# State-space stage: the sums over states ahead of the next half-round's preparation, and the convolution over two steps

## The reference, cut to the stage that the change touches

The whole program has two layers: a two-directional state-space block and a masked attention, then a retention block and a mixture of experts. Only the first of these four is touched.

## Time and profile before

| | |
|---|---|
| time, median of 3 runs | 2800.87 us (2800.44 to 2802.32) |
| profiled execution, its own time | 2804.8 us |
| span of the profiled execution | 2803.0 us |
| first and last scan of the stage (L1074, 128 of them) | 214.4 and 760.8 us |
| scans, 128 | 292.7 us busy, 44.5 us idle before them, 41.5 of it until `m_hc` |
| GpSimd products L1105, 128 | 300.2 us busy, 176.8 us idle before them, 143.0 of it until `m_y` |
| sums on TensorE L987, 512 | 276.4 us busy, 12.6 us idle before them |

### The profile page before, as it was taken

How to read it: one execution, slowest core, us unless ns; L and a number is a source line. 1 busy time by engine, 2 the same in 40 slices (tenths; PEclk the granted TensorE clock), 3 DMA queues, 4 the chain that set the end, 5 groups by cost and what they waited for, 6 DMA issues and landing times. The chain is left out here.

```text
span 2803.0 us, 38116 instructions
## 1 busy us (share of the span) xinstructions
PE 2211.9 (79%) x13669; PEld 1068.3 (38%) x13700; DVE 1827.8 (65%) x2280; ACT 1516.5 (54%) x2200; POOL 869.0 (31%) x689
## 2 busy tenths in 40 slices
PE   2437888888622999999999982599998688869998
PEld 1312333333200222222222221366665466646666
DVE  3518888888833888888888822776755599960111
ACT  2435454545200777777777782255554599963333
POOL 2216666666620000000000000333322388860000
PEclk8668999889955999999999995799999899989999
DMA  3223333333313111121121002000000300000000
GB/s 106 105 86 107 122 122 122 122 115 122 112 40 96 31 65 51 37 75 47 39 82 33 12 1 75 1 1 1 2 2 1 75 1 1 1 1 5 8 9 12
DMA packets 70971, 143.32 MB, mean 51 GB/s; under 512 B 28128, under 2 KB 37128, under 8 KB 67208
## 3 DMA queue, kind: packets, MB, share of 16 engines
q1 hardware_dynamic: 70792, 140.97, 15.4%
HBM read 122.51 MB, written 17.99 MB: 50 GB/s over the span
## 5 line engine op out<-in xcount | busy, mean ns | idle before, releaser
L680 ACT ACTIVATE b_probs<-b_score 128x512 f32<-128x512 f32 x1056 | 556.5, 603 | 333.2 <-PE b_score L619 319.1
L710 DVE TENSOR_REDUCE b_mpart<-b_small 128x2 f32<-128x1024 f32 x512 | 603.5, 1221 | 197.5 <-PE b_small L595 196.3
L1105 POOL TENSOR_TENSOR m_hc<-m_hs,m_crow 128x1024 f32<-128x1024 f32 x128 | 300.2, 2351 | 176.8 <-PE m_y L987 143.0
L619 PE MATMUL b_score<-b_q,b_k 77*128 77x512 bf16 x1024 | 319.8, 387 | 44.5 <-DMA b_qx<-b_mparts 40.6
L1074 DVE TENSOR_TENSOR_SCAN m_hs<-m_da,m_bb 128x1024 f32<-128x1024 f32 x128 | 292.7, 2287 | 44.5 <-POOL m_hc L1105 41.5
L987 PE MATMUL m_y<-m_hc,ident 128*128 128x512 f32 x512 | 276.4, 670 | 12.6 <-POOL m_hc L1105 12.5
L595 PE MATMUL b_small<-b_km,b_qm 50*128 50x512 bf16 x1024 | 208.5, 405 | 57.5 <-DMA b_qm<-q_mask 38.5
L1026 ACT ACTIVATE m_da<-m_dt,m_aneg 128x1024 f32<-128x1024 f32 x128 | 144.2, 1144 | 132.6 <-DVE m_hs L1074 131.9
L759 POOL CAST b_mparts<-b_mrow 33x128 bf16<-33x128 f32 x16 | 4.5, 283 | 612.6 <-DVE b_mrow L722 612.6
L595 PEld LDWEIGHTS b_small<-b_km,b_qm 50*128 50x128 bf16 x1024 | 49.3, 93 | 360.5 <-issue 245.2
L1683 PE MATMUL e_l<-phi,xn_T 128*128 128x256 f32 x512 | 129.9, 398 | 62.0 <-DVE e_e L1722 48.0
(11 more groups left out here) (280 smaller groups left out, 3699.3 us busy)
## 6 DMA issues: line engine op xcount, KB each, us to landing
m_crow<-bc_rows SPq DMA_DIRECT2D x128, 512.0 KB, 3.6
b_k<-k_parts SPq DMA_DIRECT2D x48, 192.0 KB
b_q<-q_parts SPq DMA_DIRECT2D x144, 64.0 KB
v_tiles<-a_vb SPq DMA_DIRECT2D x4, 2048.0 KB, 6.4
b_v<-v_tiles SPq DMA_DIRECT2D x2, 2048.0 KB, 10.9
xn_T<-v_tiles SPq DMA_DIRECT2D x2, 2048.0 KB, 8.3
q_parts<-a_spq SPq DMA_DIRECT2D x4, 768.0 KB, 3.9
k_parts<-a_spk SPq DMA_DIRECT2D x4, 768.0 KB, 5.3
```

Of the source, the lines that this page charges most:

```text
L619: mm = pe.matmul(out[:, :], kb[g][0:ROWS, j, t * P:(t + 1) * P], qb[g][0:ROWS, j, h * HALF:(h + 1) * HALF], start=True, stop=True)
L680: ac.activation(probs[:, m % 8, :], score[m % 3][:, :], ACT.Exp).then_inc(S["score_read"], 1)
L710: ve.tensor_reduce(mpart[:, s2, i:i + NT + 1:NT, h], src[:, :].rearrange("p (i n) -> p i n", i=2), AX.X, ALU.max).then_inc(S["small_read"], 1)
L1105: nc.gpsimd.tensor_tensor(hc[:, k % 2, :], hs[:, k % 2, :], c_row[:, k % RING, :], ALU.mult).then_inc(S["hc"], 1)
```

```diff
-            if n == 5:
-                if q:
-                    pe.wait_ge(S["dabs"], q)
-                if q >= 2:
-                    pe.wait_ge(S["ocp"], q - 1)
-                if q < 2:
-                    pe.wait_ge(S["wtap"], DC * (j + 1))
-                for h in range(2):
-                    for s in range(DC):
-                        lo, hi = h * HALF, (h + 1) * HALF
-                        if j == 0:
-                            lo = max(lo, s)
-                        else:
-                            hi = min(hi, L - s)
-                        by = -s if j == 0 else s
-                        mm = pe.matmul(z[:, lo:hi], w_tap[:, j, DC - 1 - s, :], K["h_T"][:, at + lo + by:at + hi + by],
-                                       start=(s == 0), stop=(s == DC - 1), skip_group_check=True)
-                mm.then_inc(S["xmm"], 1)
+            if n in (4, 5):
+                h = n - 4
+                if n == 4:
+                    if q:
+                        pe.wait_ge(S["dabs"], q)
+                    if q >= 2:
+                        pe.wait_ge(S["ocp"], q - 1)
+                    if q < 2:
+                        pe.wait_ge(S["wtap"], DC * (j + 1))
+                for s in range(DC):
+                    lo, hi = h * HALF, (h + 1) * HALF
+                    if j == 0:
+                        lo = max(lo, s)
+                    else:
+                        hi = min(hi, L - s)
+                    by = -s if j == 0 else s
+                    mm = pe.matmul(z[:, lo:hi], w_tap[:, j, DC - 1 - s, :], K["h_T"][:, at + lo + by:at + hi + by],
+                                   start=(s == 0), stop=(s == DC - 1), skip_group_check=True)
+                if n == 5:
+                    mm.then_inc(S["xmm"], 1)
...
                     if k + 2 < ROUND:
                         spread_b(k + 2)
+                    if n == 2 and q:
+                        sum_y(k - 2)
+                    if k and not (n == 1 and q):
+                        sum_y(k - 1)
                     if n == 3 and q:
                         project_out(q - 1)
                     if q + 1 < Q:
                         prepare_pe(pe, q + 1, n)
-                    if n == 2 and q:
-                        sum_y(k - 2)
-                    if k and not (n == 1 and q):
-                        sum_y(k - 1)
                 sum_y(ROUND - 1)
                 project_out(Q - 1)
```

## The result

The changed kernel takes 2788.06 us (median of 6 runs, 2786.37 to 2789.96) beside 2800.65 us for the kernel before in the same session: a ratio of 0.9951, 95% interval 0.9941 to 0.9962. That is 12.6 us less, with 10.6 to 16.5 us in the interval (2800.65 x 0.0038 and x 0.0059). In the two profiled executions the stage, from the start of its first scan to the start of its last, went from 546.4 us (214.37 to 760.78) to 531.8 us (214.32 to 746.14). Each stage time in this document is read from one profiled execution, and the two here lie 18.4 us apart (2804.8 and 2786.37 us) where the medians lie 12.6 us apart, so a difference of one or two us between stages may be no more than the scatter of single executions.

A forecast was written before the change was run, and what follows sets the result against it. The prediction took VectorE to set the pace, with the end decided at the step-size combination held by GpSimd; 2.1 us in each of seven half-rounds gives 15 us, 2800.9 - 15 = 2786 us, range 2777 to 2799.

The forecast's parts named there:

- The combination is held until GpSimd lets go: Step-size combination on VectorE: its 5.45 us row, ending 1.09 us behind the pair of GpSimd products, read as held by GpSimd.
- The chain through ScalarE starts 1.6 us later and lets the combination start later, without harm: ScalarE ahead of the step-size combination: chain starts some 1.6 us later, combination starts at about 476.8, not 475.47, ending near 478.7.
- The scan that stalled at step 8 comes 0.9 us earlier, though its spread does not: Scan at 457.08 on VectorE, waiting for GpSimd: estimated 0.9 us earlier, while its spread on TensorE cannot come forward.
- GpSimd's buffers come free about 2 us earlier in the later steps: Later steps: sums no longer stand behind a projection of 1.98 us, so GpSimd's buffers come free about 2 us earlier.
- 2.1 us per half-round, 15 us in all: End of the step-size combination: 2.1 us gained in each of seven half-rounds that prepare a next one, 15 us together.
- Splitting the convolution brings no spread forward: TensorE in the half-round's preparation: splitting the 7.02 us convolution cannot bring forward the spread for the scan at 457.08.
- TensorE is busy nearly without a break: TensorE from the projection of the half-round before to the spread for the scan at 457.08: claimed nearly no idle time.
- The way to the slower side: Later ScalarE chain keeps GpSimd's products before the combination: seven times 1.4 us, 2811 us; slower by over 0.2% given 0.13.

## Why the prediction was right

The prediction said 2786 us in a range of 2777 to 2799; the kernel took 2788.06 us, down from 2800.65 us.

**The main cause.** TensorE's new order frees GpSimd's buffers sooner. VectorE's step-size combination, a part of the preparation of the next half-round, is held until two GpSimd products that run beside it are through; these now end 1.61 us earlier (40.38 us behind the scan of step 4 before, 38.77 after), and the combination and the scan behind it come 1.61 us earlier as well. Of the 1.61 us, 0.86 are there at the scan of step 8, which no longer waits 0.95 us for GpSimd behind the convolution; most of the rest comes between the scans of steps 12 and 13, where the hold became shorter. With the order alone changed and the convolution whole, the kernel took 2788.67 us beside 2801.65 us, and the stage from first to last scan 532.9 us, where 546.4 us were before and 531.8 us are after. That the hold is real, and that through it GpSimd sets the end, is shown by lifting it: with one operand of the combination read from PSUM it took 1.20 us instead of 5.45 us at the same place beside the same two products, and the kernel before went from 2801.65 to 2785.91 us without any change of TensorE's order. With the hold lifted, the new order takes only 4.1 us from the stage instead of 14.6 us: the combination then waits for ScalarE, whose chain the new order starts later.

**The combination is held until GpSimd lets go** (read from a row of 5.45 us that ended 1.09 us behind the products): right. The distance of 1.09 us was the same before and after, and the length fell to 2.33 us. Ahead of the first half-round, where no GpSimd work runs beside it, the same instruction took 1.23 us. The Trainium skill, page "SBUF — State Buffer", section "Who interferes with whom", says that a VectorE instruction with two SBUF inputs contends with a GpSimd instruction that reads SBUF, and that one with at most one SBUF input, outside the two-port performance modes, does not. The runs agree: 5.45 us with both operands from SBUF, 1.20 us with one from PSUM.

**The chain through ScalarE starts 1.6 us later and lets the combination start later, without harm**: right. Counted from the scan of step 4, ScalarE's step came 29.28 us later before and 30.96 after, so 1.68 us later; the combination started 1.51 us later and still ended earlier. VectorE now stands 2.40 us in front of it for the logarithm.

**The scan that stalled at step 8 comes 0.9 us earlier, though its spread does not**: right for the change. Steps 4 to 8 went from 17.63 to 16.77 us, 0.86 less, and the order alone gives the same 16.77 us. The spread of the row of B for this scan came 14.87 us behind the scan of step 4, where it had come 14.81 behind; the wait of 0.95 us for GpSimd is what went. Over the seven half-rounds the stretch from step 4 to step 8 gives 8.4 of the 14.6 us.

**GpSimd's buffers come free about 2 us earlier in the later steps**: right. Its products of steps 7 to 9 start 1.7 to 2.0 us earlier, counted from the scan of step 4, and those of step 10 and after 1.6. VectorE gains little from it ahead of the combination: the scan of step 9 now waits 1.91 us for ScalarE's decay, a wait that the prediction did not have, and steps 8 to 12 went from 16.18 to 16.08 us only.

**2.1 us per half-round, 15 us in all**: the sum was nearly right, the term was mis-sized (and the prediction's own figures, 480.92 and 478.7, give 2.2). In the half-round that the prediction read, the change brings 1.61 us, not 2.1. The missing 0.5 us is a wait that I had not seen: GpSimd's product of step 10 waits for its C row, whose load stands in the DMA queue behind a store that itself waits for the preparation, which now runs later. With the store issued four steps later this product waited for the sum again, the combination took 1.8 us instead of 2.3 and ended 2.1 us earlier than in the kernel before, the time from the scan of step 12 to that of step 13 fell from 58.2 to 53.7 us over seven half-rounds, and the kernel took 2782.72 us beside 2803.01 us. That the sum still came close to 15 (14.6 us in the stage) is in part luck, because other half-rounds gave more: the first one 3.0 us (2.2 of them between the scans of steps 4 and 8, 17.62 to 15.41), and one 3.5 us, of which 1.6 come from a single slow sum in the profile of the kernel before. The medians differ by 12.6 us; their interval, 10.6 to 16.5 us, holds 12.6, 14.6 and 15 alike.

**Splitting the convolution brings no spread forward**: wrong for the split by itself. With the split alone the kernel took 2795.16 us beside 2801.65 us, and the spread for the scan of step 8 came 0.53 us sooner. The step that failed was "TensorE is busy nearly without a break": the break, 0.36 us in front of the spread and convolution of step 5, and a longer one in the first half-round, is what half a convolution can fill; it accounts for 0.36 of the 0.53 us. On top of the new order the split gives only some 1 us of the stage (532.9 to 531.8), all of it in the first half-round (16.70 to 15.41 us); the times, 2788.67 and 2788.06 us, don't tell the two apart.

**The way to the slower side** (the later chain keeps the products in front of the combination): it did not happen. The products moved forward by 1.61 us while the chain moved back, and the combination, issued 3.42 us into a pair of 4.66 us, was held only for the rest of it.

## What to carry to other kernels

Where an instruction is far longer than its like (5.45 us beside 1.23 us for the same instruction with GpSimd idle), look at what the other engine does until shortly before its end: its length may be a wait, and then what ends that other work sets the time. Order an engine's queue so that what frees a buffer for the pacing chain goes ahead of work that only prepares: here that gave 13.5 us of the stage, and splitting the work alone 5.0. Work that is moved back can start a wait of its own, as ScalarE's decay (1.91 us) and the row of C (2.05 us) did here. Two remedies for the same wait need not add: here 14.6 and 17.1 us alone gave 21.2 us together (546.4 to 525.2).

## What the runs showed of the hardware that was not expected

VectorE's combination stayed blocked through two GpSimd products in a row (it was issued 0.29 us into the first and ended 1.09 us after the second was through, close to the 1.2 us that it takes unhindered): the border between the two did not let it in. The block works in the other direction too. The timeline of GpSimd in the kernel before:

```profile
479.98 2.92 POOL L926 TENSOR_TENSOR m_bparts<-m_bres,m_bparts 32x1024 bf16<-32x1024 f32 x1
```

This small step begins 0.94 us before the combination ends (480.92) and takes 2.92 us, and in all seven half-rounds it took 2.92 or 2.93; ahead of the first half-round, behind the combination, it took 2.11 us, and with the combination's operand in PSUM 2.13 us.
